# A pipelined macaron block on one core: first-FFN work of the late chunks begun two passes ahead, and flat instruction orders

## Chip, core and metric

The kernel runs on one core of a Trainium2 chip. Its time is the device time of one execution in microseconds (us). The five engines are TensorE (PE in the rows, with PEld for its weight loads), VectorE (DVE), ScalarE (ACT), GpSimd (POOL) and the queue of DMA issues (SP).

## The reference, cut to what matters

```
x = x + 0.5 * ffn(layernorm(x))        # stage A: x is 2048 tokens x 256
x = x + attn(layernorm(x))             # stages B and M
x = x + 0.5 * ffn(layernorm(x))        # stage C
ffn(x):  gate, up = x @ lut[gate_idx].T, x @ lut[up_idx].T   # 688 x 256, LUT of 16
         return (silu(gate) * up) @ lut[down_idx].T
attn(x): xn = layernorm(x); k, v, r = (mix of xn and xn one token back) @ Wk, Wv, Wr
         att = wkv(k, v)               # recurrence over the tokens
         x = x + (sigmoid(r) * att) @ Wo
         h = relu(mix(layernorm(x)) @ Wck.T)**2               # 1024 wide
         return x + sigmoid(mix @ Wcr.T) * (h @ Wcv.T)
```

## The kernel before

The 2048 tokens are eight chunks of 256. A chunk goes through four stages: A (first FFN), B (time mix: `time_mix`, the wkv scans, `att_out`), M (channel mix: `cr`, `ck`, `cv`) and C (second FFN). The FFN weights come as indices; a first part of the program turns them into numbers in nine slices: ScalarE computes eight candidate values (leaves) for the low bit (`leaves_of`), VectorE picks among them with three masks (`bit`, `take_mask`, `choose`), and ScalarE and VectorE split the result into a high and a low part (`weight_hi`, `weight_lo`), since a product is done as three float32r products of such parts. In this first part the A stage of chunks 0 to 3 is done as a batch (`early_transposes`, `early_gate_up`, `early_down`).

Then come passes 0 to 10. Pass `it` does B of chunk `it`, M of chunk `it - 1`, C of chunk `it - 2`, the end of C (`down(1, ...)`) of chunk `it - 3`, and, in passes 0 to 3, the A stage of the late chunk `a = it`, that is chunk 4 + `it`; its `down(0, a)` follows one pass later. In A and C a tile goes from `gate_up` on TensorE over `silu` (ACT), `product` (DVE), `hidden_hi` (ACT) and `hidden_lo` (POOL) to `down`. In B, `time_mix(b, 0)` is followed by `wkv_state` (DVE), `wkv_exps` (ACT), `wkv_scans` (DVE), `denominator` (POOL), `sigmoid_exp` (ACT), `wkv_sigmoid`, `wkv_reciprocal`, `wkv_ratio` (DVE) and `att_out`; `second` (DVE) takes up the result and frees the PSUM bank that the next `time_mix(b + 1, 0)` writes.

Each engine works through its own order, written out by hand; semaphores join them. There are functions for single passes (`pass_0`, `pass_1`, `pass_mid`, `pass_late`, `pass_7`, `pass_end`). ScalarE's Silu needs another function table than its Exp; the compiler puts ACT_TABLE_LOAD where the function changes, and a `warm` activation of Exp is there to place one early. Two bit buffers and two of the three mask buffers lie in the `xs` slots of the four late chunks, so SP loads these chunks after the last `choose` (`v_sel`).

Of the kernel before, what the change touches and what calls it, by code (L numbers as in the profile page):

```python
# [31 lines left out]
LATE = NC - EARLY  # L32

# [28 lines left out]
def build(nc, x, params, lut, idx_gate, idx_up, idx_down, square, wck, wcv, out):  # L62
    with ExitStack() as ctx:  # L63
# [51 lines left out]
        xs = sb("xs", [NC, TT, C])  # L115
        z03_tok = sb("z03_tok", [TT, C])
# [58 lines left out]

        def slot(i):
            return xs[:, i].rearrange("p a b -> p (a b)").bitcast(I32)
# [12 lines left out]
        g_ident, g_clear, g_raw, g_dlo, g_zero = (sem(f"g_{n}") for n in ("ident", "clear", "raw", "dlo", "zero"))  # L190
# [53 lines left out]
        LAG = {"A": 0, "M": 1, "C": 2}  # L244
# [82 lines left out]
        def _(sp):  # L327
# [39 lines left out]
            for a in range(LATE - 4):  # L367
                sp.dma_start(xs[:, EARLY + a], chunk(EARLY + a)).then_inc(s_x[NQ + a], 16)
# [20 lines left out]
        def _(pe):  # L389
# [116 lines left out]
            def gate_up(tile, c, it):  # L506
# [3 lines left out]
                if BANKS[TILES.index(tile)] == 1:  # L510
                    need(pe, v_x1, min(it, LATE))
                    need(pe, v_out, min(max(it - 2, 0), NC))
# [43 lines left out]
            def ck(c, g, it):  # L556
# [7 lines left out]
                if g == 3:  # L564
                    need(pe, v_x1, min(it, LATE))
# [3 lines left out]
            def pass_0(it):  # L569
                a, b, c, f, d = it, it, it - 1, it - 2, it - 3  # L570
                time_mix(b, 0)
                transposes(0, a, z03_tok, (v_zl[0], a + 1))
                transposes(1, b + 1, z12_tok, (a_xn1, b + 2))
                time_mix(b, 1)
                gate_up(("A", 0), a, it)
                gate_up(("A", 1), a, it)
                time_mix(b, 2)
                gate_up(("A", 2), a, it)
                att_out(b)

            def pass_1(it):
                a, b, c, f, d = it, it, it - 1, it - 2, it - 3
                time_mix(b, 0)
                time_mix(b, 1)
                transposes(2, c, z12_tok, (a_xn2, c + 1))
                time_mix(b, 2)
                down(0, a - 1, it)
# [3 lines left out]
                transposes(1, b + 1, z12_tok, (a_xn1, b + 2))  # L591
                cr(c)
                ck(c, 3, it)
                cv(c, 0)
                transposes(0, a, z03_tok, (v_zl[0], a + 1))
                cv(c, 1)
                cv(c, 2)
                gate_up(("A", 0), a, it)
                att_out(b)
                gate_up(("A", 1), a, it)  # L600
                cv(c, 3)
                gate_up(("A", 2), a, it)

            def pass_mid(it):
                a, b, c, f, d = it, it, it - 1, it - 2, it - 3
                A, B, C_, F, D = a < LATE, b < NC, 0 <= c < NC, 0 <= f < NC, 0 <= d < NC
                A1, DA, N = A and C_, 0 <= a - 1 < LATE, b + 1 < NC
                time_mix(b, 0)
                transposes(2, c, z12_tok, (a_xn2, c + 1))
                time_mix(b, 1)  # L610
                down(0, a - 1, it)
                if D:
                    down(1, d, it)
                time_mix(b, 2)
                ck(c, 0, it)
                ck(c, 1, it)
                transposes(3, f, z03_tok, (v_zl[3], f + 1))
                ck(c, 2, it)
                cr(c)
                ck(c, 3, it)  # L620
                gate_up(("C", 0), f, it)
                transposes(1, b + 1, z12_tok, (a_xn1, b + 2))
                cv(c, 0)
                gate_up(("C", 1), f, it)
                cv(c, 1)
                transposes(0, a, z03_tok, (v_zl[0], a + 1))
                gate_up(("C", 2), f, it)
                cv(c, 2)
                cv(c, 3)
                att_out(b)  # L630
                gate_up(("A", 0), a, it)
                gate_up(("A", 1), a, it)
                gate_up(("A", 2), a, it)

            def pass_late(it):
                a, b, c, f, d = it, it, it - 1, it - 2, it - 3
                A, B, C_, F, D = a < LATE, b < NC, 0 <= c < NC, 0 <= f < NC, 0 <= d < NC
                A1, DA, N = A and C_, 0 <= a - 1 < LATE, b + 1 < NC
                time_mix(b, 0)
                transposes(2, c, z12_tok, (a_xn2, c + 1))  # L640
                time_mix(b, 1)
                if DA:
                    down(0, a - 1, it)
                down(1, d, it)
                transposes(3, f, z03_tok, (v_zl[3], f + 1))
                time_mix(b, 2)
# [37 lines left out]
            def pass_end(it):  # L684
# [3 lines left out]
                if C_:  # L688
                    transposes(2, c, z12_tok, (a_xn2, c + 1))
# [1346 lines left out]
```

## Time and profile before

| | |
|---|---|
| median of the timed runs | 451.81 us (450.24 to 451.99) |
| profiled execution, its time | 450.69 us |
| its span | 448.9 us |
| DVE, ACT, POOL busy | 330.1, 289.9, 206.8 us |

The span is what the profile covers; the profiled execution's time lies 1.8 us above it and 1.1 us under the median. In the rows, "[5.13 <-ACT z_tok L849]" behind an instruction is the idle time of its engine ahead of it and what ended that.

### The profile page before, as it was taken

What the parts mean: (1) busy time and instruction counts of PE and PEld (TensorE: products, weight loads), DVE (VectorE), ACT (ScalarE), POOL (GpSimd) and SP (SyncE); (2) the same over time, 40 slices, a digit from 0 to 9 for tenths busy, and PEclk for the clock granted to TensorE, in tenths of its full rate; (3) what the DMA queues carried; (4) which work ended last, traced back from release to release, by engine and by line L of the source; (5) the groups of instructions that cost most, each with busy time, mean ns of one, the idle gap of its engine ahead of it and who ended that gap; (6) DMA issues with size and microseconds to landing.
All of it is one profiled execution on the core that took longest, in us unless ns stands there. A gap on an engine that the chain in (4) does not pass through costs nothing. (4 is left out here: it accounts for less than half of the span.)

```text
span 448.9 us, 7520 instructions
## 1 busy us (share of the span) xinstructions
PE 383.8 (85%) x2644; PEld 353.0 (79%) x2644; DVE 330.1 (74%) x586; ACT 289.9 (65%) x519; POOL 206.8 (46%) x281
## 2 busy tenths in 40 slices
PE   0165899924958999899999999999999999999986
PEld 0154678712947898899999999999989989999986
DVE  3987888535497887868877888799799788745231
ACT  6999978237546836963687387668668658445423
POOL 3300000067527435773667384584584553644613
PEclk9998999966789999999999999999999999999999
DMA  7500001520000000000000000000000000000000
GB/s 218 182 1 1 0 1 32 179 72 0 2 0 0 1 1 1 2 1 0 1 26 0 2 2 23 1 2 23 2 1 24 1 1 24 2 1 23 2 25 23
DMA packets 10245, 10.21 MB, mean 23 GB/s; under 512 B 1456, under 2 KB 8800, under 8 KB 10208
## 3 DMA queue, kind: packets, MB, share of 16 engines
q1 hardware_dynamic: 10208, 9.74, 6.9%
q8 instruction: 21, 0.34, 0.3%
q14 instruction: 16, 0.13, 0.1%
HBM read 7.64 MB, written 2.10 MB: 22 GB/s over the span
## 5 line engine op out<-in xcount | busy, mean ns | idle before, releaser
L1846 POOL TENSOR_TENSOR hid_lo<-hval,hid_hi 128x512 fp32r<-128x512 f32 x56 | 74.7, 1338 | 74.3 <-ACT hid_hi L772 74.3
L772 ACT CAST hid_hi<-hval 128x512 fp32r<-128x512 f32 x68 | 41.9, 618 | 56.5 <-DVE hval L1306 19.9
L401 PE MATMUL gu<-z_hi,w_gu_hi 128*128 128x256 f32 (+1 forms) x264 | 67.4, 287 | 1.7 <-ACT z_hi L772 0.8
L401 PE MATMUL gu<-z_hi,w_gu_lo 128*128 128x256 f32 (+1 forms) x264 | 65.1, 279 | 0.0
L782 ACT ACTIVATE leaf<-xs,lutb,lutd 128x512 f32<-128x512 int32 (+1 forms) x72 | 50.3, 774 | 2.8 <-DVE xs L1219 2.8
L401 PEld LDWEIGHTS gu<-z_hi,w_gu_hi 128*128 128x128 f32 (+1 forms) x264 | 49.7, 188 | 2.8 <-issue 1.0
L401 PEld LDWEIGHTS gu<-z_hi,w_gu_lo 128*128 128x128 f32 (+1 forms) x264 | 49.7, 188 | 0.2
L401 PE MATMUL gu<-z_lo,w_gu_hi 128*128 128x256 f32 (+1 forms) x264 | 43.9, 277 | 0.0
L1823 POOL TENSOR_TENSOR veps<-mv,eps 128x2 f32<-128x2 f32 x8 | 3.2, 399 | 74.2 <-DVE mv L1292 73.7
L1232 DVE COPY_PREDICATED leaf<-xs,leaf 128x2048 f32<-128x2048 int32 (+3 forms) x18 | 32.1, 1785 | 6.3 <-ACT leaf L782 4.0
L401 PEld LDWEIGHTS gu<-z_lo,w_gu_hi 128*128 128x128 f32 (+1 forms) x264 | 36.1, 186 | 0.0
L401 PE MATMUL gu<-cmk_hi,w_ck_hi 128*128 128x256 f32 x128 | 34.2, 300 | 0.6 <-ACT cmk_hi L772 0.6
L1306 DVE TENSOR_TENSOR hval<-sil,gu 128x512 f32<-128x512 f32 x24 | 16.4, 682 | 23.7 <-ACT sil L916 22.5
L480 PE MATMUL bankT<-ident,z_tok 128*128 128x128 f32 x112 | 18.8, 294 | 16.8 <-ACT z_tok L849 15.2
L401 PE MATMUL gu<-w_down_hi,hid_hi 128*128 128x256 f32 x120 | 31.7, 295 | 0.0
L1316 DVE TENSOR_TENSOR hval<-sil,gu 128x512 f32<-128x512 f32 x32 | 21.4, 675 | 14.0 <-ACT sil L924 11.8
L401 PE MATMUL gu<-cmk_hi,w_ck_lo 128*128 128x256 f32 x128 | 31.6, 279 | 0.0
L401 PE MATMUL bankC<-w_cv_hi,hid_hi 128*128 128x256 f32 x128 | 31.6, 282 | 0.0
L401 PE MATMUL bankC<-w_cv_lo,hid_hi 128*128 128x256 f32 x128 | 30.9, 277 | 0.0
L401 PE MATMUL gu<-w_down_lo,hid_hi 128*128 128x256 f32 x120 | 30.3, 282 | 0.0
L480 PEld LDWEIGHTS bankT<-ident,z_tok 128*128 128x128 f32 x112 | 13.4, 149 | 21.1 <-ACT z_tok L849 18.6
L916 ACT ACTIVATE sil<-gu 128x512 f32<-128x512 f32 x24 | 14.3, 596 | 20.3 <-PE gu L401 20.2
(195 smaller groups left out, 1143.5 us busy)
## 6 DMA issues: line engine op xcount, KB each, us to landing
out<-xs SPq DMA_DIRECT2D x8, 256.0 KB, 2.1
w_sq<-in_square SPq DMA_DIRECT2D x5, 256.0 KB, 3.8
xs<-in_x SPq DMA_DIRECT2D x2, 512.0 KB, 4.9
raw_ck<-in_wck SPq DMA_DIRECT2D x2, 512.0 KB, 4.4
raw_cv<-in_wcv SPq DMA_DIRECT2D x4, 256.0 KB, 3.6
xs<-in_x SPq DMA_DIRECT2D x4, 256.0 KB, 3.9
idx_gu<-in_gate SPq DMA_DIRECT2D x5, 128.0 KB, 3.8
idx_gu<-in_up SPq DMA_DIRECT2D x5, 128.0 KB, 4.5
```

The lines of the kernel that those rows point to most:

```text
L401: mm = pe.matmul(o, l, m, start=first, stop=last, skip_group_check=True)
L480: mm = pe.transpose(bankT[:, f, t * P:(t + 1) * P], src[:, t, f * P:(f + 1) * P], ident[:])
L772: return act.copy(dst, src)
L782: ins = act.activation(leaves[n % 2][:, j, 0:cols(n)], bit0[n % 2][:, 0:cols(n)], ACT.Identity, bias=lutb[:, 2 * j:2 * j + 1], scale=lutd[ ...
L916: act.activation(sil[:, SLOTS[i]], flat(gate), ACT.Silu).then_inc(a_sil[s], 1)
L1232: dve.copy_predicated(tree[:, 0:8:2 * st, 0:cols(n)], mask[lev][:, 0:cols(n)].unsqueeze(1).to_broadcast([P, 4 >> lev, cols(n)]), tree[:, s ...
L1306: dve.tensor_tensor(h, g, flat(up), ALU.mult).then_inc(v_h[s], 1)
L1316: dve.tensor_tensor(hval[:, q], sil[:, q], flat(ck_bank(g)), ALU.mult).then_inc(v_h2, 1)
L1823: pool.tensor_tensor(veps2[:, 0], var, eps[:, 0:TT], ALU.add).then_inc(g_ve[1], 1)
L1846: pool.tensor_tensor(hid[1][:, hid_pair(tile)], whole, hid[0][:, hid_pair(tile)].bitcast(F32), ALU.subtract).then_inc(lo_of(stage, p, 1)[0 ...
```

## The change

The A stage of late chunk `a` is moved from pass `a` to pass `a - 2`: chunks 0 and 1 of the late four go ahead of the first time mix, chunk 2 into pass 0, chunk 3 into pass 1. Bits and masks get a buffer `bits` (and half of `hval`), so that the late chunks are loaded at the start. For the first slice GpSimd computes three of the eight leaves. The functions for single passes fall away: passes 3 to 6 share one function `steady`, and everything ahead of and behind them is a flat list on each engine, in a new order. No instruction's shape changes, apart from these three leaves.

```diff
+AHEAD = 2
+        bits = sb("bits", [3, W], I32)
...
-        bit0 = [slot(NC - 4), slot(NC - 3)]
-        mask = [slot(NC - 2), slot(NC - 1), z12_tok[:].rearrange("p a b -> p (a b)").bitcast(I32)]
+        bit0 = [bits[:, 0], bits[:, 1]]
+        mask = [bits[:, 2], hval[:, 0].bitcast(I32), z12_tok[:].rearrange("p a b -> p (a b)").bitcast(I32)]
...
-        LAG = {"A": 0, "M": 1, "C": 2}
+        LAG = {"A": -AHEAD, "M": 1, "C": 2}
...
-            for a in range(LATE - 4):
+            for a in range(LATE):
                 sp.dma_start(xs[:, EARLY + a], chunk(EARLY + a)).then_inc(s_x[NQ + a], 16)
...
-            sp.wait_ge(v_sel, 3 * NSL)
-            for a in range(max(LATE - 4, 0), LATE):
-                sp.dma_start(xs[:, EARLY + a], chunk(EARLY + a)).then_inc(s_x[NQ + a], 16)
...
+            def steady(it):
+                a, b, c, f, d = it + AHEAD, it, it - 1, it - 2, it - 3
                 time_mix(b, 0)
+                transposes(2, c, z12_tok, (a_xn2, c + 1))
+                down(1, d, it)
                 time_mix(b, 1)
                 time_mix(b, 2)
+                transposes(3, f, z03_tok, (v_zl[3], f + 1))
                 ck(c, 0, it)
...
             early_transposes(0)
+            early_gate_up(0, 0)
             early_transposes(1)
-            early_gate_up(0, 0)
...
+            transposes(0, 0, z03_tok, (v_zl[0], 1))
+            gate_up(("A", 0), 0, -2)
+            gate_up(("A", 1), 0, -2)
+            gate_up(("A", 2), 0, -2)
+            transposes(0, 1, z03_tok, (v_zl[0], 2))
+            down(0, 0, -1)
             transposes(1, 0, z12_tok, (a_xn1, 1))
-            pass_0(0)
...
+            gate_up(("A", 0), 1, -1)
+            gate_up(("A", 1), 1, -1)
+            gate_up(("A", 2), 1, -1)
+            time_mix(0, 0)
+            down(0, 1, 0)
+            transposes(0, 2, z03_tok, (v_zl[0], 3))
+            gate_up(("A", 0), 2, 0)
+            time_mix(0, 1)
+            time_mix(0, 2)
+            transposes(1, 1, z12_tok, (a_xn1, 2))
+            gate_up(("A", 1), 2, 0)
+            gate_up(("A", 2), 2, 0)
+            att_out(0)
...
+            def first_leaves():
+
+                pool.wait_ge(v_lutd, 1)
+                pool.wait_ge(v_bit, 1)
+                for j in (3, 2, 1):
+                    ins = pool.tensor_scalar(leaves[0][:, j, :], bit0[0][:, 0:W], lutd[:, j:j + 1], lutb[:, 2 * j:2 * j + 1],
+                                             ALU.mult, ALU.add)
+                ins.then_inc(g_leaf, 1)
...
```

TensorE's order where the batch of chunks 0 to 3 ends (the four last `early_down` pairs write bankT, bankA, bankB, bankC). Before:

```order
L407 MATMUL bankC<-w_dr,hid 128x256 x4
L480 MATMUL bankT<-ident,z_tok 128x128 x4
L407 MATMUL bankA<-mix,w_sq 128x256 x4
L480 MATMUL bankT<-ident,z_tok 128x128 x8
L407 MATMUL bankB<-mix,w_sq 128x256 x4
```

The same place of the changed kernel:

```order
L402 MATMUL bankB<-w_dr,hid 128x256 x4
L402 MATMUL bankC<-w_dr,hid 128x256 x4
L475 MATMUL bankT<-ident,z_tok 128x128 x4
L396 MATMUL gu<-z_hi,w_gu_hi 128x256
L396 MATMUL gu<-z_hi,w_gu_lo 128x256
```

Where the first time mix (bankA<-mix) stood, the gate-up products of a late chunk (gu<-z_hi) stand; the time mix comes two chunks of A later.

ScalarE's order in pass 0, around the exponentials of the first wkv (ex), the Silu of A tiles (sil) and the sigmoid's exponential (er). Before:

```order
L884 ACTIVATE ex<-ng,upw 128x256
L885 ACTIVATE ex<-ng,nupw 128x256
L888 ACTIVATE ex<-ex 128x1024
L916 ACT_TABLE_LOAD
L916 ACTIVATE sil<-gu 128x512 x2
L893 ACT_TABLE_LOAD
L893 ACTIVATE er<-bankC 128x512
L859 COPY xn<-xn 128x2
L863 ACTIVATE xn<-bankT,par 128x256 x2
```

In the changed kernel:

```order
L845 ACTIVATE ex<-ng,upw 128x256
L846 ACTIVATE ex<-ng,nupw 128x256
L849 ACT_TABLE_LOAD
L849 ACTIVATE ex<-ex 128x1024
L878 ACT_TABLE_LOAD
L878 ACTIVATE sil<-gu 128x512
L820 COPY xn<-xn 128x2
L824 ACTIVATE xn<-bankT,par 128x256 x2
L854 ACT_TABLE_LOAD
L854 ACTIVATE er<-bankC 128x512
L880 ACT_TABLE_LOAD
L880 ACTIVATE sil<-gu 128x256
```

Silu and Exp now alternate: from the first wkv exponential up to the sigmoid's there are five table loads, where before there were two, and one more pair stands ahead of this piece.

## Rows read from the trace of the kernel before

**Rows 1.** The page: span, slices of TensorE, and one group of its instructions

```profile
span 448.9 us, 7520 instructions
...
PE   0165899924958999899999999999999999999986
...
L1846 POOL TENSOR_TENSOR hid_lo<-hval,hid_hi 128x512 fp32r<-128x512 f32 x56 | 74.7, 1338 | 74.3 <-ACT hid_hi L772 74.3
```

**Rows 2.** Windows by pass: length, busy PE, PEld, DVE, ACT, POOL (count), PE clock, DMA

```profile
91.20:135.70 44.50, 23.62 (x111) 19.68 (x111) 26.99 (x52) 24.69 (x41) 25.28 (x32) 0.73 0.06 19
135.70:170.70 35.00, 33.58 (x249) 31.85 (x250) 28.12 (x55) 21.14 (x39) 19.20 (x30) 1.00 0.00 1
170.70:214.60 43.90, 41.80 (x320) 39.50 (x319) 35.08 (x63) 29.22 (x57) 26.95 (x36) 1.00 0.00 1
214.60:259.40 44.80, 44.80 (x354) 43.66 (x353) 35.99 (x64) 28.76 (x56) 27.10 (x36) 1.00 0.02 7
259.40:296.20 36.80, 36.80 (x284) 35.72 (x283) 31.40 (x56) 24.11 (x47) 22.18 (x28) 1.00 0.03 8
296.20:364.00 67.80, 66.17 (x498) 63.20 (x498) 61.07 (x110) 47.32 (x89) 41.53 (x54) 1.00 0.03 9
364.00:397.00 33.00, 31.47 (x231) 29.61 (x230) 24.08 (x42) 21.09 (x39) 17.36 (x23) 1.00 0.03 9
397.00:448.90 51.90, 44.83 (x367) 43.30 (x365) 18.74 (x37) 20.10 (x40) 19.92 (x24) 0.99 0.05 16
```

**Rows 3.** Timeline of TensorE in the first part: start, duration, idle before

```profile
25.15 1.12 PE L436 MATMUL bankB<-ident,z_tok 128*128 128x128 f32 x4 [7.06 <-ACT hval L801]
...
26.77 1.96 PE L454 MATMUL gu<-z0q_hi,w_gu_hi 128*128 128x512 f32 x4
```

**Rows 4.** Timeline of ScalarE in the first part

```profile
5.47 8.57 ACT L782 ACTIVATE leaf<-xs,lutb,lutd 128x512 f32<-128x512 int32 x12 [2.83 <-DVE xs L1219]
...
46.50 1.28 ACT L813 ACT_TABLE_LOAD   x1
...
58.65 0.60 ACT L813 ACTIVATE sil<-gu 128x512 f32<-128x512 f32 x1 [2.62 <-PE gu L454]
```

**Rows 5.** Timeline of TensorE from the end of the first part into pass 1

```profile
96.34 1.11 PE L480 MATMUL bankT<-ident,z_tok 128*128 128x128 f32 x4 [5.13 <-ACT z_tok L849]
100.68 3.41 PE L407 MATMUL bankA<-mix,w_sq 128*128 128x256 f32 x8 [3.23 <-DVE mix L1381]
...
131.05 3.59 PE L407 MATMUL bankA<-w_sq,ng 128*128 128x256 f32 x8 [4.82 <-DVE ng L1377]
135.73 1.97 PE L407 MATMUL bankA<-mix,w_sq 128*128 128x256 f32 x8 [1.09 <-DVE y L1440]
```

**Rows 6.** Chain that ended last: TensorE's products at full clock, start and duration

```profile
432.57 5.83 PE gu L401 x48
```

**Rows 7.** Timeline of GpSimd: `rsqrt_double(0)`, the `down_lo` and `normed(0)`

```profile
93.03 0.20 POOL L1823 TENSOR_TENSOR veps<-mv,eps 128x2 f32<-128x2 f32 x1 [71.12 <-DVE mv L1292]
...
95.11 2.49 POOL L1853 TENSOR_TENSOR w_down_lo<-w_dr,w_down_hi 128x512 fp32r<-128x512 f32 x2
...
98.95 1.94 POOL L1870 TENSOR_SCALAR y<-xs,scale,shift 128x256 f32<-128x256 f32 x2
```

**Rows 8.** Timeline of ScalarE: `split_late_raws`, then `wkv_exps(0)`, Silu, the sigmoid's exponential

```profile
99.43 1.99 ACT L772 CAST w_ck_hi<-raw_ck 128x1024 fp32r<-128x1024 f32 x2
101.33 2.17 ACT L772 CAST w_cv_hi<-raw_cv 128x512 fp32r<-128x512 f32 x4
...
110.87 0.63 ACT L877 ACTIVATE ex<-ng 128x512 f32<-128x512 f32 x1
...
115.81 1.28 ACT L916 ACT_TABLE_LOAD   x1
...
123.05 1.28 ACT L893 ACT_TABLE_LOAD   x1
124.34 0.60 ACT L893 ACTIVATE er<-bankC 128x512 f32<-128x512 f32 x1
```

More of the change, by code:

```diff
@@ L590, in pass_1 @@
                 ck(c, 2, it)
-                transposes(1, b + 1, z12_tok, (a_xn1, b + 2))
+                ck(c, 3, it)
                 cr(c)
[L593 to L633, printed above, removed]
@@ new lines, in _ @@
+            cv(0, 3)
+            att_out(1)
+            gate_up(("A", 0), 3, 1)
+            gate_up(("A", 1), 3, 1)
+            transposes(2, 1, z12_tok, (a_xn2, 2))
+            gate_up(("A", 2), 3, 1)
+            time_mix(2, 0)
+            time_mix(2, 1)
+            down(0, 3, 2)
+            transposes(3, 0, z03_tok, (v_zl[3], 1))
+            time_mix(2, 2)
+            ck(1, 0, 2)
+            ck(1, 1, 2)
+            ck(1, 2, 2)
+            cr(1)
+            ck(1, 3, 2)
+            transposes(1, 3, z12_tok, (a_xn1, 4))
@@ new lines, in _ @@
+            gate_up(("C", 0), 0, 2)
+            cv(1, 0)
+            cv(1, 1)
+            gate_up(("C", 1), 0, 2)
+            cv(1, 2)
+            att_out(2)
+            gate_up(("C", 2), 0, 2)
+            cv(1, 3)
+            steady(3)
+            steady(4)
+            steady(5)
+            steady(6)
+            time_mix(7, 0)
+            transposes(2, 6, z12_tok, (a_xn2, 7))
+            down(1, 4, 7)
+            time_mix(7, 1)
+            time_mix(7, 2)
+            transposes(3, 5, z03_tok, (v_zl[3], 6))
@@ new lines, in _ @@
+            ck(6, 0, 7)
+            ck(6, 1, 7)
+            cr(6)
+            ck(6, 2, 7)
+            ck(6, 3, 7)
+            cv(6, 0)
+            gate_up(("C", 0), 5, 7)
+            cv(6, 1)
+            att_out(7)
+            gate_up(("C", 1), 5, 7)
+            gate_up(("C", 2), 5, 7)
+            cv(6, 2)
+            transposes(2, 7, z12_tok, (a_xn2, 8))
+            cv(6, 3)
+            down(1, 5, 8)
+            ck(7, 0, 8)
+            ck(7, 1, 8)
+            cr(7)
+            ck(7, 2, 8)
@@ new lines, in _ @@
+            z_low(0, 3)
+            wkv_ratio(1)
+            third(0)
+            tmix_whole(2, 0)
+            second(1)
+            second_stats(1)
+            product(("A", 0), 3, 1)
+            tmix_whole(2, 1)
+            third_stats(0)
+            product(("A", 1), 3, 1)
+            channel_dx(1)
+            product(("A", 2), 3, 1)
+            wkv_state(2)
+            cmix_whole(1, 0)
+            tmix_whole(2, 2)
+            cmix_whole(1, 1)
+            wkv_scans(2, 0)
+            cmk_lo(1)
@@ new lines, in _ @@
+            tmix_whole(3, 1)
+            product(("C", 1), 0, 2)
+            tmix_whole(3, 2)
+            second(2)
+            second_stats(2)
+            product(("C", 2), 0, 2)
+            steady(3)
+            steady(4)
+            steady(5)
+            steady(6)
+            third(5)
+            third_stats(5)
+            wkv_state(7)
+            channel_dx(6)
+            cmix_whole(6, 0)
+            cmix_whole(6, 1)
+            wkv_scans(7, 0)
+            cmk_lo(6)
+            wkv_scans(7, 1)
@@ new lines, in _ @@
+            product(("C", 2), 5, 7)
+            channel_dx(7)
+            cmix_whole(7, 0)
+            cmix_whole(7, 1)
+            third(6)
+            cmk_lo(7)
+            third_stats(6)
+            relu_square(7, 0, 8)
+            last(5)
+            relu_square(7, 1, 8)
+            relu_square(7, 2, 8)
+            z_low(3, 6)
+            relu_square(7, 3, 8)
+            product(("C", 0), 6, 8)
+            product(("C", 1), 6, 8)
+            product(("C", 2), 6, 8)
+            third(7)
@@ L2001, in build @@
+            hidden_lo(("C", 0), 7)
+            hidden_lo(("C", 1), 7)
+            hidden_lo(("C", 2), 7)
         return nc
```

1091 lines of the change are left out of this document (451 added, 640 removed).

## The prediction

> **What bounds the kernel now.** I read the page first, for the slices of TensorE: it is full from the fourteenth slice on, and has a hole of about two slices from the ninth to the twelfth [rows 1]. Then the windows between the starts of the passes [rows 2]. In passes 2 to 7 (170.7 to 397 us) TensorE is busy for 95 to 100% of the time at a clock of 1.00; the other engines follow. From 91.2 to 135.7, which is the way from the end of the first part through pass 0, it is busy for 23.62 of 44.50 us, at a granted clock of 0.73. The timeline shows why: after the last `early_down` TensorE waits 5.13 us for the first normalised chunk, 3.23 for the first mix, and 4.82 for the wkv result ahead of `att_out(0)`, and what runs behind these waits takes nearly twice as long, 3.41 and 3.59 us for eight pieces that take 1.97 at 135.73 [rows 5]. The reader is to see that there was nothing else in TensorE's order to do there. The first part ahead of it is bound differently: TensorE begins its first gate-up only at 26.77, behind a wait of 7.06 us for the second pair of chunks, and ends at 91.2 [rows 3, 2]; ScalarE works without a pause from 5.47 until it first waits for TensorE ahead of 58.65 [rows 4].
>
> **The sum** is made against the span, 448.9 us, in three parts: 91.2 to the end of the first part, 79.5 from there to the start of pass 2 at 170.7, and 278.2 for passes 2 to 10 [rows 2].
>
> *First part.* What comes off ScalarE: three leaves of 8.57 / 12 = 0.71 us each [rows 4], 2.1 us, and two table loads, the one of 1.28 at 46.50 that brings Silu back [rows 4], and that of the decay's Exp ahead of it, of the same length; `decay` now comes after the last Silu of this part. Together 4.7 us from a stretch in which ScalarE never waits. GpSimd's three leaves are not in the trace; its two-input 128x512 instruction takes 1.34 us [rows 1], so three come to some 4 us beside five leaves (3.6 us) on ScalarE, and VectorE's first choice needs both. TensorE may follow sooner, since `early_gate_up(0, 0)` no longer stands behind the second transposes. The statistics of a late chunk go onto VectorE here, but `constants` and two products leave the stretch ahead of the last choice, and I cost that at nothing; were VectorE without slack it would be a microsecond. The bounds for this part are a gain of 1.0 (only GpSimd's leaves shorten the first choice) and of 7.06 (the whole wait of [rows 3] is gone). I take ScalarE's 4.7, to which it is nearest, since ScalarE is the engine without a pause: the part ends at 86.5.
>
> *From there to pass 2.* Put 0 at the end of the last `early_down`. A product of 256 columns takes 5.83 / 48 = 0.12 us at full clock [rows 6]; a chunk's `gate_up` has 66 of them, 8.0 us, its `down` 34, 4.1 us; transposes about 0.6 (half of 1.11 [rows 5]). TensorE: transposes and the copy of z, 1.3; `gate_up` of late chunk 0 to 9.3; transposes to 9.9. Then `down(0, 0)` needs `hidden_lo` of all its tiles, and GpSimd is late: the statistics of chunk 0 are there at 1.8 (91.2 to 93.03 before [rows 2, 7]), then `rsqrt_double(0)`, the three `down_lo` and `normed(0)` take 7.9 (93.03 to 98.95 + 1.94 [rows 7]), three `hidden_lo` 4.1 (1.34 each [rows 1], the last in two parts), a second `rsqrt_double` 2.1 (93.03 to 95.11 [rows 7]): 15.9. TensorE does part of `down` meanwhile and ends it at 16.6. Next transposes, `gate_up` of chunk 1, `time_mix(0, 0)` (2.0 at full clock [rows 5]), `down(0, 1)`, transposes: 16.6 + 0.6 + 8.0 + 2.0 + 4.1 + 0.6 = 31.9. On ScalarE `split_late_raws` (1.99 + 2.17 = 4.2 us [rows 8]) now stands ahead of `z_hi(0, 2)`, which ends at about 33. All of this TensorE does with short waits only, so I take its clock as full.
>
> Here the new order pays. ScalarE must now do `wkv_exps(0)`, two Silu, the affine of chunk 1 and the sigmoid's exponential in turn. The two exponential groups take 4.9 us without a load (110.87 to 115.81 [rows 8]); five loads at 1.28 make 6.4; the sigmoid's exponential 0.60 [rows 8], two Silu of the same size 1.2, the affine I put at twice 0.60. Sum 14.3: the exponential ends at 47.3. From there to `att_out(0)` VectorE took 6.1 us before (124.34 + 0.60 to 131.05 [rows 8, 5]); it starts at 53.4. TensorE has by then done `gate_up` of chunk 2, two time mixes and transposes, 33 + 8.0 + 3.9 + 0.6 = 45.5, so it waits 7.9 us, longer than before (4.82 [rows 5]), and `att_out(0)` runs slowly again. From its start to `time_mix(1, 0)` it was 4.7 (131.05 to 135.7 [rows 5, 2]); I keep that: 58.1. Pass 1 has the same work on TensorE as pass 1 before, 35.0 [rows 2], with the residual and third part of VectorE's order moved about: pass 2 starts at 93.1 instead of 79.5.
>
> On the cost of a table load the Trainium skill says otherwise (ScalarE: Activation LUTs, section What ACT_TABLE_LOAD costs): besides 1283 ns for the load it counts about 1380 ns of drain, 2.66 us for each switch. Here the load at 123.05 takes 1.28 us and the sigmoid's exponential begins at 124.34, 0.01 us after its end [rows 8], so the trace does not show that drain behind it. By the page the five loads would end 6.9 us later, and the estimate below would be 443.8.
>
> *Passes 2 to 10.* Passes 2, 3 and 4 now hold no A stage (but for `down(0, 3)`, which stands in pass 2 in place of a `down(1)`), and have the work of passes 5 and 6: 67.8 / 2 = 33.9 each [rows 2]. Before they took 43.9, 44.8 and 36.8. So 5 x 33.9 + 33.0 + 51.9 = 254.4 instead of 278.2. The cover for this is VectorE, busy for 61.07 of 67.8 us in passes 5 and 6 [rows 2]: it has 3.4 us of slack a pass, and if a new order spends that, the pass is longer. The tail keeps its products and I keep its time.
>
> **Sum**: 86.5 + 93.1 + 254.4 = 434.0 us of span; with the 1.8 us around it and the 1.1 us by which the median lies above the profiled execution, 436.9. The gain is 4.7, minus 13.6 in the middle, plus 23.8. The other edits cost nothing: the loads of the late chunks are early on SP and the DMA engines have room there; the added semaphore waits (`g_leaf`, the older statistics) are for work long done.
>
> **The rivals.**
>
> *The wkv chain of pass 0 is worse than priced.* If each table switch in that chain costs TensorE as much as load and a second load's length, five more of 1.28 = 6.4 us come on top of the wait at `att_out(0)`: 443.3. For it: ScalarE, VectorE and GpSimd take turns there, and GpSimd has the raw weights to split just before. Against it: the 0.01 us between load and exponential [rows 8]. The Trainium skill's page named above would give nearly the same.
>
> *The first part does not move.* TensorE has 64.4 us from 26.77 to 91.2 [rows 3, 2], most of it work. If only the 1.0 us is gained: 440.6.
>
> *The later passes do not shrink fully,* the change not doing what it says: passes 2 to 4 stay at 36.8, the length of pass 4 [rows 2], because VectorE takes over as the bound. 3 x 2.9 = 8.7: 445.6. Against it: VectorE is busy for 30.5 us in a pass of 33.9.
>
> *Slower.* In `steady`, `down(1, d)` (4.1 us) stands ahead of `time_mix(b, 1)`, whose result `wkv_scans` needs. If nothing covers that, each of passes 3 to 7 ends 4.1 us later: 436.9 + 20.5 = 457.4. It decides from 14.9 / 5 = 3.0 us a pass. Against it: VectorE has `channel_dx`, `last`, two `cmix_whole` and `cmk_lo` to do between `wkv_state` and the scans in the new order, which is most of 4 us of work.
>
> **How the numbers follow.** I give the forecast 0.70, the worse chain 0.10, the unmoved first part 0.07, the unshrunk passes 0.05, the slower case 0.08. The first four are all faster by over 2.3 us, that is 0.5%, about what a measurement of this kernel can tell from no change; of their 0.92 I take off 0.04 for two or more of them together, which could end at the time of before. The forecast's own range is 431 to 443: down by 2.4 for the larger bound of the first part and by some 4 if the wait at `att_out(0)` is half as long, up by 6.4 for the chain. To hold 8 in 10 the range reaches from 431 to 446, which leaves out the slower case and the far ends.
>
> **What would show it.** The first gate-up should begin near 20 us and the last `early_down` end at 86 to 87. Behind it the products of chunk A follow within about 1.5 us, at full clock. One long wait should stand ahead of the first `att_out`, near 8 us, released by VectorE, with table loads filling ScalarE; the next time mix follows some 4.7 us later, and pass 2 starts near 180. From there starts of passes should lie 33.9 apart, and the tail should be 51.9. The prediction is wrong if waits for VectorE in passes 3 to 6 sum to more than 3 us a pass, if the first part still ends at 90 or later, or if the middle holds several waits with a granted clock of 0.5 behind each.

## The result

The changed kernel takes 429.1 us (median of 4 runs, 427.18 to 430.08), the kernel before in the same series 451.64 (450.24 to 451.99). The ratio is 0.9501 with a 95% interval of 0.9462 to 0.954: 22.5 us faster, where 14.9 were forecast, and below the range of 431 to 446. The profiled execution has a span of 427.3 us, 21.6 less than before [rows 1].

The page of the changed kernel, first line, TensorE's slices and its clock:

```profile
span 427.3 us, 7557 instructions
...
PE   0259899997993999999999999999999999999986
...
PEclk9997999999997699999999999999999999999999
```

The hole of two slices from the ninth on [rows 1] is gone; what is left of it is one slice, the thirteenth. The clock falls in that slice and the next, to 0.7 and 0.6 (and to 0.7 in the fourth, in the first part). From the fifteenth slice on TensorE is full at full clock, as before.

Windows of the changed kernel: first part, its end to `time_mix(0, 0)`, pass 0, pass 1, pass 2, passes 3 to 6, the rest (columns as in [rows 2]):

```profile
0.00:86.80 86.80, 61.20 (x245) 47.06 (x245) 69.82 (x119) 70.90 (x116) 14.72 (x35) 0.96 0.26 80
86.80:111.79 24.99, 21.84 (x180) 20.89 (x179) 12.04 (x30) 13.87 (x26) 15.01 (x30) 1.00 0.10 33
111.79:143.20 31.41, 22.23 (x143) 19.68 (x141) 22.50 (x43) 26.06 (x41) 16.54 (x13) 0.84 0.00 1
143.20:180.35 37.15, 36.22 (x253) 33.75 (x253) 27.98 (x54) 21.66 (x42) 21.72 (x33) 0.95 0.01 1
180.35:213.41 33.06, 32.71 (x246) 31.39 (x245) 28.90 (x49) 22.10 (x41) 16.39 (x23) 1.00 0.00 1
213.41:346.10 132.69, 132.26 (x995) 126.91 (x994) 119.39 (x217) 94.68 (x178) 79.50 (x109) 1.00 0.03 9
346.10:427.30 81.20, 75.18 (x596) 72.75 (x594) 42.67 (x78) 40.75 (x77) 36.77 (x45) 1.00 0.04 14
```

Against [rows 2] the prediction's three parts read: first part 91.2 to 86.8 (4.4 less; forecast 4.7 less); from there to pass 2, 79.5 to 93.55 (14.05 more; forecast 13.6 more); passes 2 to 10, 278.2 to 246.95 (31.25 less; forecast 23.8 less). The first two are right to half a microsecond, the second of them with the help of two errors that cancel (below). The third is off by 7.45 us: passes 2 to 6 take 165.75 where I had 5 x 33.9 = 169.5, and the rest takes 81.2 where I kept 84.9.

TensorE's timeline of the changed kernel, answering to [rows 3, 5]:

```profile
20.13 2.05 PE L449 MATMUL gu<-z0q_hi,w_gu_hi 128*128 128x512 f32 x4 [2.35 <-ACT z0q_hi L733]
...
84.63 2.19 PE L402 MATMUL bankC<-w_dr,hid 128*128 128x256 f32 x8
86.75 0.66 PE L475 MATMUL bankT<-ident,z_tok 128*128 128x128 f32 x4
...
138.54 3.78 PE L402 MATMUL bankA<-w_sq,ng 128*128 128x256 f32 x8 [7.32 <-DVE ng L1314]
143.20 3.75 PE L402 MATMUL bankA<-mix,w_sq 128*128 128x256 f32 x8 [0.88 <-DVE y L1377]
```

The first gate-up starts at 20.13 (said: near 20). The normalised chunk is ready when the first part ends, so the wait of 5.13 us there [rows 5] is gone. One long wait stands ahead of the first `att_out`, 7.32 us (said: 7.9), and what follows runs at half pace, 3.78 and 3.75 us for pieces that take 1.97 at full clock [rows 5].

ScalarE in the wait ahead of that `att_out`:

```profile
121.54 1.06 ACT L841 ACTIVATE ex<-ex 128x1024 f32<-128x1024 f32 x1
122.62 1.28 ACT L878 ACT_TABLE_LOAD   x1
123.92 0.60 ACT L878 ACTIVATE sil<-gu 128x512 f32<-128x512 f32 x1
...
131.60 1.28 ACT L854 ACT_TABLE_LOAD   x1
132.90 0.60 ACT L854 ACTIVATE er<-bankC 128x512 f32<-128x512 f32 x1
```

The sigmoid's exponential ends at 133.50, that is 46.7 us after the end of the first part (said: 47.3). A load takes 1.28 us and begins 0.02 us after the instruction ahead of it. The page of the Trainium skill that the prediction weighed (ScalarE: Activation LUTs, What ACT_TABLE_LOAD costs) adds a drain of about 1380 ns to each switch; these rows have no room for one, so the measurement stands.

TensorE's waits in the passes that hold only B, M and C, first the kernel before (296.2 to 364, two passes), then the changed one (213.41 to 346.1, four passes); columns are the sum in us, the number of waits, the longest:

```profile
PE bankT L480 <- ACT z_tok L849: 1.6, 3, 1.1
```

```profile
PE bankT L475 <- ACT z_tok L810: 0.2, 1, 0.2
```

The wait at the transposes for a normalised chunk, 0.8 us a pass before, is nearly gone. So a pass takes 33.17 us (132.69 / 4), of which TensorE is busy for 33.07, instead of 33.9.

### The profile page after: what moved, and what is told of

Same layout as the page of the kernel before. It is cut to its first block and busy times, and to the rows that moved or that the text cites. A ratio compares the mean times of both kernels' runs of the same rounds, so it can differ in the third digit from the quotient of the medians.

```text
span 427.3 us, 7557 instructions
## 1 busy us (share of the span) xinstructions
PE 381.7 (89%) x2644; PEld 352.4 (82%) x2644; DVE 323.3 (76%) x586; ACT 290.0 (68%) x518; POOL 200.6 (47%) x284
## 5 line engine op out<-in xcount | busy, mean ns | idle before, releaser
L396 PE MATMUL gu<-z_hi,w_gu_hi 128*128 128x256 f32 (+1 forms) x264 | 68.3, 290 | 2.8 <-ACT z_hi L733 2.4
L743 ACT ACTIVATE leaf<-bits,lutb,lutd 128x512 f32<-128x512 int32 (+1 forms) x69 | 48.2, 771 | 3.9 <-DVE bits L1154 3.2
L1792 POOL TENSOR_TENSOR kv_m<-ex,state 128x512 f32<-128x512 f32 x8 | 9.9, 1242 | 49.7 <-DVE state L1283 49.7
L396 PE MATMUL gu<-cmk_hi,w_ck_hi 128*128 128x256 f32 x128 | 33.0, 291 | 0.0
L1310 DVE RECIPROCAL kv_m<-n 128x256 f32<-128x256 f32 x16 | 27.2, 1729 | 0.2
L396 PEld LDWEIGHTS gu<-w_down_hi,hid_hi 128*128 128x128 f32 x120 | 22.9, 191 | 2.1 <-DVE hval L1246 2.1
```

The source lines that it names most:

```text
L396: mm = pe.matmul(o, l, m, start=first, stop=last, skip_group_check=True)
L743: ins = act.activation(leaves[n % 2][:, j, 0:cols(n)], bit0[n % 2][:, 0:cols(n)], ACT.Identity, bias=lutb[:, 2 * j:2 * j + 1], scale=lutd[ ...
L1310: dve.reciprocal(kv_m[:, f], n2[:, f]).then_inc(v_rc, 1)
L1792: pool.tensor_tensor(kv_m[:], ex[:, 2], state[:, 2, :, 0:CT], ALU.mult).then_inc(g_d1, 1)
```

## The experiments

The question is where the 7.45 us of passes 2 to 10 came from. Theory 1: the new order of these passes, which the prediction costed at nothing. Theory 2: the order costs and gives nothing, and the passes are shorter for another reason, such as what they find ready. All kernels compute the whole reference. Times are compared with runs of the kernel before on the same chip (medians 450.8 to 452.0). The clock granted in single stretches differs from execution to execution, which moves a span by 1 to 2 us; so I compare stretches of full clock where I can. Passes 3 to 6 are such a stretch: in the seven profiled executions that have the new order there on all engines they take 132.56 to 132.71 us.

### The old order of passes 3 to 6

```diff
             def steady(it):          # TensorE; DVE, ACT and POOL likewise
                 transposes(2, c, z12_tok, (a_xn2, c + 1))
-                down(1, d, it)
                 time_mix(b, 1)
-                time_mix(b, 2)
+                down(1, d, it)
                 transposes(3, f, z03_tok, (v_zl[3], f + 1))
+                time_mix(b, 2)
...
             def steady(it):          # GpSimd
-                rsqrt(3, f)
                 both(c)
                 normed(b)
+                rsqrt(3, f)
...
                 hidden_lo(("C", 0), f)
-                rsqrt(2, b)
                 hidden_lo(("C", 1), f)
+                rsqrt(2, b)
```

> The changed kernel, with its passes 3 to 6 in the order that the kernel before has for its late passes, on all four engines; buffers, first part, passes 0 to 2 and 7 to 10 as in the changed kernel. Theory 1 (the order of the late passes is what shortens them, by taking TensorE's waits for normalised chunks away): these passes take 33.9 us each again instead of 33.1, the span is 427.3 + 4 x 0.75 = 430.3, the time about 432, and waits for z_tok of about 0.6 us a pass come back. Theory 2 (the passes are shorter for another reason, such as buffers that come free earlier or a later start of the GpSimd chain, and the order costs nothing): 33.1 us each, span 427.3, time 429.

Measured: 434.64 us, ratio 0.9633 (0.9591 to 0.9675), span 431.5. Window of passes 3 to 6, and TensorE's first two waits in them:

```profile
212.19:349.04 136.85, 131.84 (x995) 126.40 (x994) 121.74 (x217) 94.31 (x177) 84.58 (x107) 1.00 0.03 9
```

```profile
221.78 0.66 PE L475 MATMUL bankT<-ident,z_tok 128*128 128x128 f32 x4 [1.47 <-ACT z_tok L810]
...
249.59 0.66 PE L475 MATMUL bankT<-ident,z_tok 128*128 128x128 f32 x4 [1.09 <-ACT z_tok L810]
```

The same work at the same clock takes 136.85 instead of 132.69 us, 1.04 a pass, more than the 0.75 expected. TensorE's busy time does not grow (131.84), its waits do; all of them are for a normalised chunk:

```profile
PE bankT L475 <- ACT z_tok L810: 5.0, 4, 1.5
```

Theory 1 holds and theory 2 falls for these passes.

### The old order of passes 7 to 10

The edit puts the lists of `pass_7` and `pass_end` of the kernel before in place of the flat end on each engine; on TensorE, for example:

```diff
             time_mix(7, 0)
             transposes(2, 6, z12_tok, (a_xn2, 7))
-            down(1, 4, 7)
             time_mix(7, 1)
+            down(1, 4, 7)
             time_mix(7, 2)
-            transposes(3, 5, z03_tok, (v_zl[3], 6))
             ck(6, 0, 7)
             ck(6, 1, 7)
             cr(6)
+            transposes(3, 5, z03_tok, (v_zl[3], 6))
```

> The changed kernel, with its passes 7 to 10 in the order of the kernel before on all four engines; all else as in the changed kernel. Theory 1 (order): from the start of pass 7 to the end takes 84.9 us again instead of 81.2, span 431.0, time about 432.8. Theory 2 (the tail was shortened by what it finds ready when it begins): 81.2 us, span 427.3, time 429.

Measured: 431.47 us, ratio 0.9564 (0.9524 to 0.9605), span 429.4. Window from pass 7 to the end:

```profile
344.57:429.40 84.83, 77.37 (x596) 74.45 (x594) 42.52 (x78) 41.01 (x77) 36.22 (x45) 0.98 0.04 14
```

84.83, the length of before (84.9 [rows 2]), where the changed kernel has 81.20. But the clock here is 0.98, and the changed kernel's own order, in the run `e7_grouped_second` below, takes 82.66 at that clock. So the order is worth 2.2 to 3.6 us here; TensorE idles for 7.46 instead of 6.02 us. The lower clock does not belong to the old order: of the fourteen profiled executions with the changed kernel's tail, six take 81.1 to 81.3 us and eight 82.5 to 82.8, at clocks of 0.97 to 1.00. The three with the old one take 84.6 to 84.9, at 0.98 to 1.00, longer than every one of the fourteen. Theory 1 holds.

### One line of GpSimd's order, late and early

```diff
                 hidden_lo(("C", 0), f)      # e8: the changed kernel
-                rsqrt(2, b)
                 hidden_lo(("C", 1), f)
+                rsqrt(2, b)
```

The run `e9_pool_early` is the reverse: the old order of passes 3 to 6 everywhere, with this one line as in the changed kernel.

> The changed kernel, with one line moved: in passes 3 to 6 GpSimd does rsqrt(2,b) after the hidden_lo of pair (C,1) again, as the kernel before did. Theory 1a (of the order it is this GpSimd chain alone that made TensorE wait): each of these passes loses most of the 1.04 us that the whole old order cost, four passes take 136 to 137 us instead of 132.7, the time is about 432.5. Theory 1b (the delays of VectorE's statistics, of GpSimd and of ScalarE add up, and the new order leaves 1.4 us of slack, so that one of them alone is hidden): four passes take 132.7 to 133.5, time 429 to 430.

> The kernel with the old order of passes 3 to 6, in which one line is new: GpSimd does rsqrt(2,b) ahead of the hidden_lo of pair (C,1), as in the changed kernel. Theory 1a: most of the 1.04 us a pass comes back, four passes take 133 to 134 us instead of 136.85, time about 431. Theory 1b: VectorE's statistics end 0.8 us later than in the changed kernel and ScalarE has hidden_hi of (C,2) first, so that less than half comes back: four passes take 135 to 136.5 us, time 432.5 to 434.

Measured: `e8_pool_late` 430.86 us, ratio 0.954 (0.9496 to 0.9584), and 134.13 us for the four passes, 0.36 a pass more; `e9_pool_early` 434.5, ratio 0.963 (0.9599 to 0.9661), and 137.90, more than with the old order whole. The four passes in the one and the other:

```profile
213.21:347.34 134.13, 132.87 (x994) 127.38 (x993) 125.09 (x217) 93.50 (x176) 79.90 (x108) 1.00 0.03 9
```

```profile
211.75:349.65 137.90, 132.19 (x995) 126.43 (x994) 123.23 (x217) 94.94 (x177) 83.03 (x108) 1.00 0.03 9
```

Theory 1a falls. The sizes of theory 1b are missed too, in both runs: it had at most 133.5 and at most 136.5. A wait of TensorE in `e9_pool_early`:

```profile
255.74 0.66 PE L475 MATMUL bankT<-ident,z_tok 128*128 128x128 f32 x4 [1.37 <-ACT z_tok L810]
```

It stands 9.57 us behind the start of its pass at 246.17, at `transposes(3, f)`. In the old order TensorE waited at one of two places, at `transposes(2, c)` behind the start of the pass (249.59) or there (221.78), once a pass; with the first freed, it waits at the second in every pass.

### GpSimd's whole order, and VectorE's whole order, put into the old one

```diff
             def steady(it):          # e11: GpSimd
+                rsqrt(3, f)
                 both(c)
                 normed(b)
-                rsqrt(3, f)
                 denominator(b)
...
             def steady(it):          # e12: VectorE
                 channel_dx(c)
+                last(d)
                 cmix_whole(c, 0)
                 cmix_whole(c, 1)
                 cmk_lo(c)
...
-                last(d)
```

> The kernel with the old order of passes 3 to 6 on TensorE, VectorE and ScalarE, and the changed kernel's order on GpSimd: rsqrt(3,f) first in the pass, rsqrt(2,b) ahead of the hidden_lo of (C,1). Theory 2a (two chains of normalised chunks take turns at holding TensorE, z12 at the pass's start and z03 9.6 us on, both through GpSimd, and both have to come earlier): the z03 wait of 1.4 us goes too, four passes take 132.7 to 134 us instead of 136.9 (old order) and 137.9 (one line), time 430 to 431. Theory 2b (what holds the z03 chain is VectorE's third_stats or ScalarE's place for normalise(3)): at least 136 us, time 433 or more.

> The kernel with the old order of passes 3 to 6 on TensorE, ScalarE and GpSimd, and the changed kernel's order on VectorE. Theory 2a: GpSimd still does both chains late, TensorE's waits stay near 1.1 to 1.4 us a pass, four passes take 136 to 137.5 us, time 434. Theory 2b: VectorE's order carries it, four passes take 134.5 us or less, time 432 or less.

Measured: `e11_pool_new` 436.23 us, ratio 0.9639 (0.9609 to 0.9668), four passes 138.48; `e12_dve_new` 452.33, ratio 1.0016 (0.9995 to 1.0038), four passes 153.07. The four passes in the one and the other:

```profile
214.90:353.38 138.48, 132.94 (x995) 126.39 (x993) 124.33 (x217) 94.79 (x177) 81.09 (x108) 1.00 0.03 9
```

```profile
214.66:367.73 153.07, 137.20 (x994) 129.19 (x993) 124.33 (x216) 94.34 (x176) 80.23 (x105) 0.98 0.02 8
```

Neither engine's order alone carries the gain. Theory 2a falls by both runs. Theory 2b had at least 136 for `e11_pool_new`, which came true, but its price for VectorE's order, 134.5 or less, did not; the new order on ScalarE alone, its other half, was not run. One instruction of VectorE in `e12_dve_new`, in the pass that starts at 251.80:

```profile
261.28 0.69 DVE L1368 SCALAR_TENSOR_TENSOR xs<-gu,xs 128x512 f32<-128x512 f32 x1 [3.06 <-PE gu L402]
```

This is `last(d)`. Early in VectorE's order it waits 3.06 us for `down(1, d)`, which TensorE's old order brings later, and the wkv scans and all behind them wait with it. These waits sum to 10.5 us in the four passes, and a second kind, for a `hidden_lo` that GpSimd's old order has late, to 10.1; TensorE then waits 11.7 us for `ng` at `att_out`.

### The old order on one engine alone

```diff
-            def steady(it): ...      # that engine's new order of passes 3 to 6
+            def steady(it): ...      # its old one; the three others as in the changed kernel
```

> The changed kernel, with passes 3 to 6 in the old order on TensorE alone. Theory 3 (the orders of the engines belong together: TensorE's, which puts down(1,d) ahead of two of the three parts of time_mix, is what VectorE's early last(d) needs): last(d) waits some 3 us for down(1,d) in every pass, as with the new order on VectorE alone, and four passes take 145 us or more instead of 132.7, time above 440. Theory 4 (TensorE's order is of no account, VectorE's waits come from ScalarE or GpSimd): 132.7 to 135 us, time 429 to 432.

> The changed kernel, with passes 3 to 6 in the old order on ScalarE alone. Theory 3: ScalarE's moves (normalise(2,b) ahead of the last hidden_hi, the relus earlier) are small beside the 1.4 us of slack of the z12 chain, four passes take 133 to 135 us, time 429.5 to 431.5. Theory 5 (ScalarE's place of normalise(2,b) is the one that carries the 1.04 us a pass): 136 us or more, time 432 or more.

> The changed kernel, with passes 3 to 6 in the old order on VectorE alone. Theory 3: VectorE's order has to fit TensorE's, and last(d) late is no wait for anyone at once; the chain of normalised chunks is late by 1 us, four passes take 135 to 138 us, time 432 to 435. Theory 4: VectorE's own order does not matter while the others are new, 132.7 to 134 us, time 429 to 430.5.

Measured: TensorE old 441.71 us, ratio 0.9785 (0.9752 to 0.9818); ScalarE old 449.57, ratio 0.9969 (0.995 to 0.9987); VectorE old 452.48, ratio 1.0024 (1.0005 to 1.0043). Windows of passes 3 to 6, one row from each:

```profile
213.92:358.47 144.55, 134.19 (x995) 126.18 (x994) 119.88 (x217) 94.75 (x178) 79.11 (x109) 1.00 0.03 9
```

```profile
214.42:367.68 153.26, 140.74 (x994) 132.93 (x993) 125.34 (x217) 94.95 (x178) 82.75 (x109) 0.94 0.02 8
```

```profile
212.22:368.22 156.00, 141.40 (x994) 135.65 (x993) 123.07 (x216) 95.01 (x179) 81.47 (x109) 0.93 0.02 8
```

All old: 136.85. All new: 132.69. One old among new: 144.55, 153.26, 156.00. In the last two the clock fell with the waits (0.94 and 0.93), so that TensorE's busy time grew by 8.5 and 9.1 us; its idle time alone, 0.43 us in the changed kernel, is 10.4, 12.5 and 14.6. Theory 3 holds in its first sentence, that the orders belong together; its sizes for ScalarE (133 to 135) and VectorE (135 to 138) were far too small. Theory 5 has the number for ScalarE (136 or more), but not the cause: TensorE's waits for normalised chunks come to 1.3 us in that run. GpSimd's whole old order among the three new ones was not run; its one line, `e8_pool_late`, costs 1.4. What waits: with TensorE old, `last(d)` on VectorE; with ScalarE old, VectorE's product of tile C 0, placed early, for a Silu that ScalarE has late; with VectorE old, TensorE for the bank that ScalarE's `tanh` has to free, and VectorE for the next chunk.

```profile
258.30 0.69 DVE L1368 SCALAR_TENSOR_TENSOR xs<-gu,xs 128x512 f32<-128x512 f32 x1 [2.31 <-PE gu L402]
```

```profile
280.10 0.69 DVE L1243 TENSOR_TENSOR hval<-sil,gu 128x512 f32<-128x512 f32 x1 [3.10 <-ACT sil L878]
```

```profile
276.17 0.39 PE L396 MATMUL bankC<-w_cv_hi,hid_hi 128*128 128x256 f32 x1 [3.60 <-ACT th L865]
```

```profile
282.32 0.69 DVE L1341 TENSOR_TENSOR dx<-xn 128x512 f32<-128x512 f32 x1 [6.16 <-ACT xn L824]
```

### The first part alone

```diff
+        bits = sb("bits", [3, W], I32)          # in the kernel before
...
-            for a in range(LATE - 4):
+            for a in range(LATE):
...
+            early_gate_up(0, 0)
             early_transposes(1)
-            early_gate_up(0, 0)
...
-            leaves_of(0, (3, 2))
-            leaves_of(0, (1, 0))
+            leaves_of(0, (0,))
```

> The kernel before, with the changed kernel's first part alone: bits and masks in buffers of their own, the early loads, the three leaves on GpSimd, the new order of the early work and the late decay(); passes 0 to 10 as before. Theory A (the first part's gain carries over whole): the first part ends near 86.8 instead of 91.2, every later pass starts 4.4 us earlier, time 451.6 - 4.4 = 447.2. Rival B (pass 0 waits for a load or a split that ends at a fixed time, and takes the gain back): time 451.

Measured: 446.03 us, ratio 0.9897 (0.9877 to 0.9917), span 444.2. Windows: the first part, from there to pass 2, the rest:

```profile
0.00:87.75 87.75, 62.37 (x244) 47.31 (x244) 67.61 (x107) 69.82 (x113) 11.08 (x26) 0.96 0.26 79
87.75:165.98 78.23, 56.88 (x358) 51.04 (x359) 55.94 (x109) 44.54 (x78) 44.45 (x62) 0.85 0.04 11
165.98:444.20 278.22, 265.24 (x2044) 254.57 (x2042) 206.34 (x371) 170.47 (x323) 155.65 (x197) 1.00 0.03 9
```

Passes 2 to 10 take 278.2 as before and everything is 4.7 us earlier. The first part gives 3.45 of this, not the 4.4 expected, and the way to pass 2 another 1.27: with `decay` late, ScalarE finds the table of Exp in place there, and the load of 1.28 us that stands at 106.70 in the kernel before is not needed (TensorE's wait behind it is 3.97 us instead of 5.14). Theory A holds: the gain of the first part is not taken back behind it.

### Leaves and decay in the first part

```diff
             leaves_of(0, (5, 4))                # e3; first_leaves() of GpSimd is left out
-            leaves_of(0, (0,))
+            leaves_of(0, (3, 2))
+            leaves_of(0, (1, 0))
...
             leaves_of(4, (5, 4))                # e4
+            decay()
...
             early_silu(5, 1)
-            decay()
```

> The changed kernel, with the first three bit leaves, which it gives to GpSimd, on ScalarE as before. Theory A (ScalarE sets the pace of the first part, so a leaf more on it is on the path): the first part ends 1 to 2 us later, at 88 to 89, time 430 to 431. Rival B (the first part waits for the loads and for TensorE, and the leaves on GpSimd only move work): the first part ends at 86.8 as it does, time 429.

> The changed kernel, with decay() back in the middle of the first part, which brings two more table loads of ScalarE (1.28 us each) there. Theory A (ScalarE bounds the first part): it ends 2.6 us later, at 89.4, time 431.7. Rival B (ScalarE has slack there): 86.8, time 429, or below by what the late decay() costs between the first part and pass 0.

Measured: `e3_lut_act` 431.07 us, ratio 0.9545 (0.9509 to 0.9581); `e4_decay_early` 431.48, ratio 0.9553 (0.9524 to 0.9583). The transposes behind the last `early_down`, at 86.75 in the changed kernel, in the one and the other:

```profile
90.19 0.66 PE L475 MATMUL bankT<-ident,z_tok 128*128 128x128 f32 x4
```

```profile
91.38 0.66 PE L475 MATMUL bankT<-ident,z_tok 128*128 128x128 f32 x4
```

The first part ends 3.44 and 4.63 us later, each more than ScalarE's added work (2.1 and 2.6 us) and more than theory A had (1 to 2, and 2.6). So ScalarE's work is on the path, and rival B falls. It is not the whole path: in both runs ScalarE also waits twice for TensorE's `early_gate_up`, 1.1 and 2.5 us (ahead of 62.13 and 67.50 in `e3_lut_act`), where the changed kernel has one such wait of 1.38 (ahead of 64.06). Why TensorE is later there by more than the added work was not followed. The medians rise by 2.0 and 2.4 only; in these profiles pass 1 had full clock and took 35.58 and 35.43 us instead of 37.15. Either edit alone brings back most of the first part's 4.4 us, so the two gains do not add up.

### Exponentials together in pass 0

```diff
             wkv_exps(0, 0)                      # ScalarE
-            silu(("A", 0), 2, 0)
             wkv_exps(0, 1)
+            sigmoid_exp(0)
+            silu(("A", 0), 2, 0)
             silu(("A", 1), 2, 0)
...
-            sigmoid_exp(0)
```

VectorE's order is fitted to this: the products of the first two A tiles, which stood on either side of the scans, come behind `wkv_sum` and behind `wkv_ratio`. In `e7_grouped_second` VectorE also does `second(0)` and `second_stats(0)` ahead of `tmix_whole(1, 1)`. In `e10_early_scan` half of the splits of the late weights come later on ScalarE and GpSimd, and TensorE has, on top of that:

```diff
             down(0, 1, 0)
+            time_mix(0, 1)
             transposes(0, 2, z03_tok, (v_zl[0], 3))
             gate_up(("A", 0), 2, 0)
-            time_mix(0, 1)
```

> The changed kernel, with ScalarE in pass 0 taking all exponentials of the first time mix together (both of wkv and those of the sigmoid) ahead of the Silus, so that two of its table loads are left out and the last exponential comes earlier; VectorE's order is fitted to it. Theory A (the wait of att_out(0) is made of ScalarE's table loads and of the Silus between the exponentials): the exponentials are done about 5 us earlier, att_out(0) starts 4 to 5 us earlier, the time is about 425. Rival B (the chain is bound by GpSimd's splits and denominators or by VectorE's reciprocals as well): att_out(0) moves by at most 2 us, time 427.5 to 429.

> As the run before, and VectorE also does the residual and the statistics that the second FFN part waits for ahead of what it mixes for the next chunk. Theory A: the wait of TensorE behind att_out(0) goes as well, time_mix(1,0) starts at about 136.5 instead of 143.2 and the time is about 423. Rival B: what is moved back is wanted by time_mix(1,0) itself, so that it starts no earlier than in the run before, time as there or 1 to 2 us above.

> As e7_grouped_second, and TensorE does time_mix(0,1) straight behind down(0,1), and ScalarE and GpSimd leave the splits of the late channel weights' second half for behind the exponentials and the denominator. Theory A (the wait at att_out(0) is a chain on VectorE of some 12.6 us that begins at the product of the exponentials with time_mix(0,1)'s bank): that product starts at about 122.2 instead of 124.9, att_out(0) 2.5 us earlier, at about 135.7, and the time is about 426. Rival B (what gates att_out(0) is TensorE's own gate-up work or the gu buffer, free only when VectorE has made a product): att_out(0) moves by less than 1 us, time about 428.

Measured: 429.92 us, ratio 0.9541 (0.9497 to 0.9584); 428.29, ratio 0.949 (0.946 to 0.952); 427.5, ratio 0.9492 (0.9463 to 0.9521). TensorE in `e6_grouped`:

```profile
133.19 0.38 PE L396 MATMUL gu<-z_hi,w_gu_hi 128*128 128x256 f32 x1 [3.72 <-DVE hval L1243]
...
137.92 3.60 PE L402 MATMUL bankA<-w_sq,ng 128*128 128x256 f32 x8 [1.47 <-DVE ng L1314]
143.72 2.88 PE L402 MATMUL bankA<-mix,w_sq 128*128 128x256 f32 x8 [2.20 <-DVE y L1377]
```

ScalarE's last exponential in `e6_grouped`:

```profile
126.24 0.60 ACT L854 ACTIVATE er<-bankC 128x512 f32<-128x512 f32 x1 [0.49 <-PE bankC L402]
```

It ends at 126.84 instead of 133.50, with one table load ahead of it since the first wkv exponential, at 120.71, instead of five: four loads are gone, not the two that were expected. Yet `att_out` starts only 0.62 us earlier: rival B's bound of 2 us holds, though the time, 429.92, lies above its 427.5 to 429. The wait of 7.32 us has become three, 3.72, 1.47 and 2.20, all for VectorE. The first of them, for the buffer of the gate-up, comes with the edit itself, which has VectorE's product of the first A tile late. VectorE's chain takes 12.6 us from the product at 124.58 to the ratio, now without a pause. Three of its instructions take longer than in the changed kernel, 1.83, 1.31 and 1.64 us instead of 0.80, 0.68 and 0.69; the last two run while GpSimd computes the denominator (129.14 to 131.99), which in the changed kernel is done before they begin. So part of what the loads gave was spent there.

In `e7_grouped_second` `att_out` starts at 138.24 and `time_mix(1, 0)` at 142.02, where theory A had 136.5. That is 1.7 us earlier than in `e6_grouped`, and 1.6 of it is the clock, `att_out` taking 1.99 us instead of 3.60; so rival B is the nearer.

The product that begins VectorE's chain waits for TensorE's second time mix. In `e10_early_scan`, where TensorE does this time mix earlier:

```profile
124.43 0.69 DVE L1281 TENSOR_TENSOR kv_m<-ex,bankB 128x512 f32<-128x512 f32 x1 [2.73 <-ACT ex L841]
```

```profile
132.31 0.39 PE L396 MATMUL gu<-z_hi,w_gu_hi 128*128 128x256 f32 x1 [3.23 <-DVE hval L1244]
...
137.23 1.99 PE L402 MATMUL bankA<-w_sq,ng 128*128 128x256 f32 x8 [1.31 <-DVE ng L1315]
140.94 1.97 PE L402 MATMUL bankA<-mix,w_sq 128*128 128x256 f32 x8 [1.71 <-DVE y L1378]
```

Now ScalarE's exponential is late for it, behind the split of z, and the product starts 0.5 us earlier than in `e7_grouped_second` (124.90), not 2.7 as expected; `att_out` starts 1.0 us earlier than there and 1.3 earlier than in the changed kernel. This lies between theory A (2.5) and rival B (under 1) and decides for neither. `time_mix(1, 0)` comes at 140.94 instead of 143.20. This version has the lowest median, 1.6 us under the changed kernel's, but the intervals overlap widely.

## Why the prediction was right or wrong

*What bounds the kernel*: right. The windows named the stretch from 91.2 to pass 2, with its clock of 0.73, as the place where TensorE had nothing to do [rows 2, 5].

*First part, 86.5*: measured 86.8. Taking ScalarE's work as the path was right, as the two runs with a leaf group and `decay` put back show. By the sum of instructions alone either would have cost 2.1 or 2.6; they cost 3.44 and 4.63, together nearly twice the gain that both had given, so the agreement of the sum owes something to luck.

*From there to pass 2, 93.1*: measured 93.55. `time_mix(0, 0)` comes 25.0 us behind the end of the first part, the wait at `att_out(0)` is 7.32 instead of 7.9, `time_mix(1, 0)` comes at 56.4 instead of 58.1, and pass 1 took 37.15 instead of 35.0, at a clock of 0.95. The 1.7 us by which pass 1 began early and the 2.15 by which it was longer cancel, which is luck. What I got wrong is the nature of the wait: I read it as ScalarE's table loads, and with four of the five removed `att_out` came only 0.62 us earlier, since VectorE's chain and the buffer of the gate-up take their place.

*Passes 2 to 10, 254.4*: this step failed, measured 246.95. It has two terms, and both were taken unchanged from before. "5 x 33.9" priced the new order of passes 3 to 6 at nothing; it gives 132.69 us for these four instead of 135.6, and pass 2 takes 33.06. "The tail keeps its products and I keep its time" did the same for passes 7 to 10: 81.2 instead of 84.9. The old orders put back show it: 4.2 us for passes 3 to 6, 2.2 to 3.6 for the tail. For the 0.84 us of pass 2 no old order was put back, and their cause stays open. I had both durations in the windows, 66.17 us busy of 67.80 and 31.47 + 44.83 of 84.9 [rows 2], and did not ask what the idle 1.6 and 8.6 us were, nor whether the new order, which the difference showed on every engine, took them away. The mechanism of the change was right; this term was mis-sized by 7.45 us, which less the small errors of the other two parts (0.3 and 0.45 the other way) is the whole 6.7 us of the span. The last 1.1 us between 436.9 and 429.1 is the term by which the median lay above the profiled execution before; after, the two agree.

*The rivals.* The worse wkv chain falls by the middle, 93.55. The unmoved first part and the later passes that do not shrink fall by the windows. The slower case, `down(1, d)` ahead of two time mixes, falls too: with TensorE's old order alone the passes are 3.0 us longer each, so this place is what the others need. My reason against it, the work that VectorE has between, was the right one: among VectorE's waits in passes 3 to 6 of the changed kernel none is for the second time mix. By the page of the Trainium skill on table loads it would have been 443.8; the trace does not have its drain.

*Not shown by itself*: the A stages two passes ahead without the new orders were not run. That they pay in passes 2 to 4 and cost in the middle is read from the windows.

## What to carry to other kernels

When a change rewrites the order on several engines, no stretch keeps its time because its products are the same: take the engine's idle time in that stretch as a term of its own, from nothing to all of it, and look up which wait it is. Orders on engines that work through them one after another are one design: three engines in the new order and the fourth (TensorE, ScalarE or VectorE) in the old one cost 12 to 23 us here, the lower clock included, where all old cost 4, so test an order whole and not engine by engine. A wait that ends on one engine may have two more behind it; removing four table loads (5.1 us) and ending the exponentials 6.7 us earlier moved what waited for them by 0.62.

## What the runs showed of the hardware

GpSimd's `nmean`, 128x2 elements, takes 0.20 us alone, but beside a VectorE mix it took 1.17, and it ended within 0.05 us of the mix; in each of the four passes 3 to 6 it took 1.16 to 1.18. GpSimd and then VectorE in the kernel with the old order of passes 3 to 6, and GpSimd in the changed kernel:

```profile
245.80 1.17 POOL L1725 TENSOR_TENSOR nmean<-mv,minus 128x2 f32<-128x2 f32 x1
```

```profile
246.04 0.88 DVE L1318 SCALAR_TENSOR_TENSOR mix<-dx,par,xn 128x256 f32<-128x256 f32 x2
```

```profile
244.80 0.20 POOL L1725 TENSOR_TENSOR nmean<-mv,minus 128x2 f32<-128x2 f32 x1
```

The Trainium skill (GPSIMD Engine Reference, section 1. Specifications) says that GpSimd's interfaces to SBUF are shared with VectorE, with contention when a VectorE instruction has two inputs there; the mix reads `dx` and `xn`, and the rows agree.

The granted clock of the same instructions differs between executions: pass 1 took 37.15 us at 0.95 in the changed kernel and 35.43 at 1.00 in the run with the old order of passes 3 to 6, which has the same pass 1; the tail took 81.20 at 1.00 and 82.66 at 0.98 in the same order:

```profile
344.34:427.00 82.66, 76.68 (x596) 74.24 (x594) 42.68 (x78) 40.71 (x77) 36.69 (x45) 0.98 0.04 14
```

Two microseconds of a span are therefore not yet a difference between two orders; the windows at full clock are.
